# Gate projection of a gated linear-attention layer in four column groups, with gates summed on VectorE

## The edit

The gate weights, padded with zeros from 8 to 32 columns, become the stationary operand, and the tokens of tile j move through column group j of TensorE (`tile_position`). The result holds 128 tokens on the columns, and tile and head on the partitions (32 for each tile, 8 of them used). The bias is loaded as a column for each of the four groups. ScalarE's two functions and VectorE's three operations now run over 128x128 values. VectorE then sums over the tokens of each half, adds both sums, and spreads the three sums with the identity over a 128x96 tile, which the same product with ones turns into the values for all partitions. The order of the three kinds changes from (first half, all, second half) to (first half, second half, all).

```diff
@@ -45,6 +45,7 @@
     assert D == P and DK == P and T == BANK and H == 2 * HB and NT == 4 and NSEQ % 2 == 0
     SCALE = 1.0 / float(np.sqrt(DK))
     NR = 2 * H
+    GR = P // NT
 
     with ExitStack() as ctx:
         def sb(name, shape, dt=F32):
@@ -66,7 +67,7 @@
         wo_in = sb("wo_in", [P, HW])
         wg_in = sb("wg_in", [H, D])
         ffn_in = sb("ffn_in", [P, 3, D])
-        bg_all = sb("bg_all", [P, H])
+        bg_col = sb("bg_col", [P, 1])
         gain_all = sb("gain_all", [P, 1])
         mu = sb("mu", [P, 2])
         one_minus_mu = sb("one_minus_mu", [P, 2])
@@ -79,7 +80,7 @@
         ident16 = sb("ident16", [P, P], BF16)
         all_ones = sb("all_ones", [P, P])
         woT = sb("woT", [P, H, D])
-        small_wT = sb("small_wT", [P, 3 * D + H])
+        small_wT = sb("small_wT", [P, 3 * D + GR])
         w_hi = sb("w_hi", [P, 3 * HW], F32R)
         w_lo = sb("w_lo", [P, 3 * HW], F32R)
         a_hi = sb("a_hi", [P, HW], F32R)
@@ -109,9 +110,11 @@
         ffn = sb("ffn", [P, T])
         f_exp = sb("f_exp", [P, T])
         g_act = pair("g_act", [P, T])
-        zb = sb("zb", [P, NT, H])
-        z_neg = sb("z_neg", [P, NT, H])
-        z_l1p = sb("z_l1p", [P, NT, H])
+        zb = sb("zb", [P, P])
+        z_neg = sb("z_neg", [P, P])
+        z_l1p = sb("z_l1p", [P, P])
+        z_log = sb("z_log", [P, P])
+        z_sums = sb("z_sums", [P, 3])
         log_g = sb("log_g", [P, 3, NT, H])
         decay = pair("decay", [P, 2, NT, H])
         q_decay = pair("q_decay", [P, NT, H, 2])
@@ -179,6 +182,8 @@
         zneg_ready = sem("zneg_ready")
         zexp_done = sem("zexp_done")
         zl1p_ready = sem("zl1p_ready")
+        zlog_ready = sem("zlog_ready")
+        zsums_ready = sem("zsums_ready")
         logg_ready = sem("logg_ready")
         gates_filled = sem("gates_filled")
         decay_ready = sem("decay_ready")
@@ -291,7 +296,9 @@
             sp.dma_start(wg_in[:, :], Wg).then_inc(small_loaded, 16)
             for n, w in enumerate((Wr, Wkf, Wvf)):
                 sp.dma_start(ffn_in[:, n, :], w).then_inc(small_loaded, 16)
-            sp.dma_start(bg_all[:, :], bg.partition_broadcast(P)).then_inc(small_loaded, 16)
+            sp.wait_ge(small_ready, 1)
+            for j in range(NT):
+                sp.dma_start(bg_col[j * GR:j * GR + H, :], bg.rearrange("(p o) -> p o", o=1)).then_inc(small_loaded, 16)
             sp.dma_start(wq_in, Wq.rearrange("(h e) c -> e h c", h=H)).then_inc(wq_loaded, 16)
             sp.dma_start(wk_in, Wk.rearrange("(h e) c -> e h c", h=H)).then_inc(wk_loaded, 16)
             sp.dma_start(gain_all[:, :], gain.partition_broadcast(P)).then_inc(small_loaded, 16)
@@ -333,7 +340,7 @@
         V_BEFORE_EXP = (0, 1, 3)
         DVE_MASKS = (1, 2, 3)
         PE_MASKS = tuple(j for j in range(NT) if j not in DVE_MASKS)
-        NSMALL = 16 * 8
+        NSMALL = 16 * (7 + NT)
         GAINED = (5, 6)
 
 
@@ -377,8 +384,9 @@
             def z_stage(s, par):
                 pe.wait_ge(xhi_ready, s + 1)
                 for j in range(NT):
-                    last = pe.matmul(MI[:, j * H:(j + 1) * H], xT[par][:, 1 + j * P:1 + (j + 1) * P],
-                                     small_wT[:, 3 * D:3 * D + H], start=True, stop=True)
+                    last = pe.matmul(MI[j * GR:(j + 1) * GR, 0:P], small_wT[:, 3 * D:3 * D + GR],
+                                     xT[par][:, 1 + j * P:1 + (j + 1) * P], start=True, stop=True,
+                                     tile_position=(0, j * GR))
                 last.then_inc(z_filled, 1)
 
             def gate_stage(s):
@@ -642,16 +650,16 @@
 
             def gate_log_stage(s):
                 act.wait_ge(zneg_ready, s + 1)
-                act.activation(z_l1p[:, :, :], z_neg[:, :, :], ACT.Exp).then_inc(zexp_done, 1)
+                act.activation(z_l1p[:, :], z_neg[:, :], ACT.Exp).then_inc(zexp_done, 1)
                 act.wait_ge(zexp_done, s + 1)
-                act.activation(z_l1p[:, :, :], z_l1p[:, :, :], ACT.Ln, bias=1.0).then_inc(zl1p_ready, 1)
+                act.activation(z_l1p[:, :], z_l1p[:, :], ACT.Ln, bias=1.0).then_inc(zl1p_ready, 1)
 
             def decay_stage(s, par):
                 act.wait_ge(gates_filled, s + 1)
                 n = NT * H
                 act.activation(q_decay[par][:, :, :, 1], MI[:, 0:n].rearrange("p (j h) -> p j h", j=NT), ACT.Exp)
-                act.activation(decay[par][:, 0, :, :].rearrange("p j h -> p (j h)"), MI[:, n:2 * n], ACT.Exp)
-                act.activation(decay[par][0:CH, 1, :, :].rearrange("p j h -> p (j h)"), MI[0:CH, 2 * n:3 * n],
+                act.activation(decay[par][:, 0, :, :].rearrange("p j h -> p (j h)"), MI[:, 2 * n:3 * n], ACT.Exp)
+                act.activation(decay[par][0:CH, 1, :, :].rearrange("p j h -> p (j h)"), MI[0:CH, n:2 * n],
                                ACT.Exp).then_inc(decay_ready, 1)
 
             def r_stage(s):
@@ -793,6 +801,8 @@
 
         @block.vector
         def _(dve):
+            dve.memset(bg_col[:, :], 0.0)
+            dve.memset(small_wT[:, 3 * D + H:3 * D + GR], 0.0)
             dve.memset(eps[:, 0:1], LN_EPS)
             dve.memset(eps[:, 1:2], RMS_EPS).then_inc(small_ready, 1)
             for b in range(2):
@@ -829,19 +839,26 @@
 
             def z_stage(s):
                 dve.wait_ge(z_filled, s + 1)
-                dve.tensor_tensor(zb[:, :, :], MI[:, 0:NT * H].rearrange("p (j h) -> p j h", j=NT),
-                                  bg_all[:, :].rearrange("p (o h) -> p o h", o=1).broadcast_to([P, NT, H]), ALU.add)\
-                    .then_inc(zb_done, 1)
+                dve.tensor_scalar(zb[:, :], MI[:, 0:P], bg_col[:, 0:1], None, ALU.add).then_inc(zb_done, 1)
                 dve.wait_ge(zb_done, s + 1)
-                dve.scalar_tensor_tensor(z_neg[:, :, :], zb[:, :, :], -1.0, zb[:, :, :], ALU.mult, ALU.min)\
+                dve.scalar_tensor_tensor(z_neg[:, :], zb[:, :], -1.0, zb[:, :], ALU.mult, ALU.min)\
                     .then_inc(zneg_ready, 1)
 
             def gate_stage(s):
                 dve.wait_ge(zl1p_ready, s + 1)
-                for kind, rows in ((0, slice(0, CH)), (1, slice(0, P)), (2, slice(CH, P))):
-                    last = dve.scalar_tensor_tensor(log_g[rows, kind, :, :], zb[rows, :, :], 0.0, z_l1p[rows, :, :],
-                                                    ALU.min, ALU.subtract)
-                last.then_inc(logg_ready, 1)
+                dve.scalar_tensor_tensor(z_log[:, :], zb[:, :], 0.0, z_l1p[:, :], ALU.min, ALU.subtract)\
+                    .then_inc(zlog_ready, 1)
+                dve.wait_ge(zlog_ready, s + 1)
+                dve.tensor_reduce(z_sums[:, 0:2], z_log[:, :].rearrange("p (a t) -> p a t", a=2), AX.X, ALU.add)\
+                    .then_inc(zsums_ready, 1)
+                dve.wait_ge(zsums_ready, s * 2 + 1)
+                dve.tensor_tensor(z_sums[:, 2:3], z_sums[:, 0:1], z_sums[:, 1:2], ALU.add).then_inc(zsums_ready, 1)
+                dve.wait_ge(zsums_ready, s * 2 + 2)
+                dve.tensor_tensor(
+                    log_g[:, :, :, :],
+                    ident[:, :].rearrange("p (o j r) -> p o j r", o=1, r=GR)[:, :, :, 0:H].broadcast_to([P, 3, NT, H]),
+                    z_sums[:, :].rearrange("p (k o q) -> p k o q", o=1, q=1).broadcast_to([P, 3, NT, H]),
+                    ALU.mult).then_inc(logg_ready, 1)
 
             HALF = T // 2
 
@@ -878,7 +895,7 @@
                         last = dve.tensor_tensor(split_dst(n, False), SETUP[n % 4], split_dst(n, True).bitcast(F32),
                                                  ALU.subtract)
                 elif n == 0:
-                    last = dve.tensor_copy(small_wT[:, :], SETUP[n % 4][:, 0:3 * D + H])
+                    last = dve.tensor_copy(small_wT[:, 0:3 * D + H], SETUP[n % 4][:, 0:3 * D + H])
                 else:
                     last = dve.tensor_copy(woT[:, (n - 7) * HB:(n - 6) * HB, :].rearrange("p h d -> p (h d)"),
                                            SETUP[n % 4])
@@ -898,7 +915,6 @@
             norm_stats(0, 0, 16)
             shift_stage(0)
 
-            dve.memset(log_g[:, :, :, :], 0.0)
             for b in range(2):
                 dve.memset(q_decay[b][:, :, :, 0], 1.0)
                 dve.memset(decay[b][CH:P, 1, :, :], 1.0)
```

## The computation

```python
xn = layernorm(x)                                     # (16, 512, 128)
q, k, v = (xn @ W.T per head, 8 heads of 128)
g = sigmoid(xn @ Wg.T + bg)                           # (16, 512, 8) -> per head
q, k = rms_norm(q) * qk_gain, rms_norm(k)
# chunks of C = 64 tokens
y_in = softmax(mask(q k^T / sqrt(128))) v             # inside a chunk
kv = k^T v
gamma = exp(sum(log(g), over the 64 tokens of a chunk))
# over the chunks: y_cross = q @ state; state = state * gamma + kv
s = (y_in + y_cross) @ Wo.T
f = sigmoid(xr @ Wr.T) * (relu(xk @ Wk.T)**2 @ Wv.T)   # xr, xk mix a token with the one before
out = x + s * silu(f)
```

## Where the time went without the edit

| | before |
|---|---|
| median of 3 runs | 980.67 us (980.35 to 983.02) |
| the profiled execution: time, span | 983.5 us, 981.7 us |
| TensorE matmul busy (PE) | 921.4 us, 94% |
| TensorE weight load busy (PEld) | 781.4 us, 80% |
| VectorE busy (DVE) | 866.2 us, 88% |
| ScalarE busy (ACT) | 745.7 us, 76% |
| GpSimd busy (POOL) | 602.1 us, 61% |
| mean granted TensorE clock | 0.994 |
| chain that ended last, by engine | PE 54%, DVE 26%, ACT 10%, issue 3%, DMA 3%, POOL 2% |

### One profiled run, no edit

One profiled execution on the slowest core, in us unless ns is written; L12 is line 12 of the kernel. 1 busy time (PEld: TensorE's weight loads), 2 busy tenths in 40 slices (PEclk: granted clock), 3 DMA queues, 4 the chain that ended last, 5 costly groups with the idle time before them and its releaser, 6 DMA issues.

```text
span 981.7 us, 17942 instructions
## 1 busy us (share of the span) xinstructions
PE 921.4 (94%) x5820; PEld 781.4 (80%) x5820; DVE 866.2 (88%) x1368; ACT 745.7 (76%) x3113; POOL 602.1 (61%) x511
## 2 busy tenths in 40 slices
PE   5899999999999999999999999999999999999995
PEld 4688887887878888887887887788787887888785
DVE  4399898988989899898989989899998989989895
ACT  5787878778787887878788787877878788787761
POOL 1275674856567485675757567485665757567482
PEclk9999999999999999999999999999999999999997
DMA  4132222223132132222213222132313213212220
GB/s 115 44 108 87 77 87 97 66 87 119 45 119 87 50 115 87 82 82 108 91 51 120 79 84 87 45 119 87 119 44 109 98 44 120 86 66 87 87 101 19
DMA packets 40988, 83.67 MB, mean 85 GB/s; under 512 B 3512, under 2 KB 32576, under 8 KB 32704
## 3 DMA queue, kind: packets, MB, share of 16 engines
q1 hardware_dynamic: 40896, 82.53, 23.5%
HBM read 77.80 MB, written 4.72 MB: 84 GB/s over the span
## 4 chain that ended last, share of the span: by engine, by line
PE 54%; DVE 26%; ACT 10%; issue 3%; DMA 3%; POOL 2%; SPq 1%; POOLq 0%; ACTq 0%; DVEq 0%
PE PJ L412 24%; PE OUT L454 9%; PE SC L551 6%; PE OUT L462 6%; DVE r_sig L851 5%; PE SC L442 5%; ACT vp L695 3%; DVE p_q L935 3%; POOL att L1109 2%; DVE total L983 2%; DVE own L976 2%; ACT xn L611 2%; ACT wqk_in L681 2%; DVE woT L891 2%; DMA factors<-factors_hbm 2%
## 5 line engine op out<-in xcount | busy, mean ns | idle before, releaser
L681 ACT ACTIVATE wqk_in<-PJ 128x128 f32<-128x128 f32 x1024 | 271.2, 297 | 13.0 <-PE PJ L412 11.2
L681 ACT ACTIVATION_READ_ACCUMULATOR wqk_in<-PJ 128x1 f32 x1024 | 232.2, 229 | 0.0
L1109 POOL TENSOR_TENSOR att<-own,inv_total 64x512 f32<-64x512 f32 x64 | 94.9, 1483 | 187.9 <-DVE inv_total L985 187.9
L412 PE MATMUL PJ<-w_hi,xT_hi 128*128 128x512 f32 x384 | 180.7, 471 | 14.0 <-ACT vp L695 12.7
L412 PE MATMUL PJ<-w_lo,xT_hi 128*128 128x512 f32 x384 | 151.9, 396 | 0.0
L412 PE MATMUL PJ<-w_hi,xT_lo 128*128 128x512 f32 x384 | 151.8, 395 | 0.0
L935 DVE TENSOR_TENSOR p_q<-p_raw,factors 128x512 f32<-128x512 f32 x128 | 127.8, 1038 | 23.6 <-DMA factors<-factors_hbm 23.3
L1076 POOL TENSOR_TENSOR wo_in<-p_q,q_decay 128x512 f32<-128x512 f32 x96 | 126.8, 1340 | 34.3 <-DVE p_q L935 34.3
L1087 POOL TENSOR_TENSOR v_lo<-wv_in,v_hi 128x512 fp32r<-128x512 f32 x96 | 124.4, 1315 | 19.2 <-ACT v_hi L633 19.2
L551 PEld LDWEIGHTS SC<-xT,p_q 128*128 128x128 f32 x1024 | 124.5, 192 | 9.9 <-DVE p_q L935 3.8
L454 PEld LDWEIGHTS OUT<-vp,attT 128*128 128x128 f32 x1024 | 126.9, 196 | 6.3 <-issue 0.8
(11 more groups left out here) (144 smaller groups left out, 1941.1 us busy)
## 6 DMA issues: line engine op xcount, KB each, us to landing
factors<-factors_hbm SPq DMA_DIRECT2D x64, 1024.0 KB, 4.5
xs<-in_x SPq DMA_DIRECT2D x16, 256.0 KB, 5.0
y<-in_x SPq DMA_DIRECT2D x16, 256.0 KB, 2.7
out<-y SPq DMA_DIRECT2D x16, 256.0 KB, 2.3
factors_hbm<-factorsT SPq DMA_DIRECT2D x64, 8.0 KB, 1.3
wqk_in<-in_Wq SPq DMA_DIRECT2D x1, 512.0 KB, 4.6
wqk_in<-in_Wk SPq DMA_DIRECT2D x1, 512.0 KB, 5.7
wo_in<-in_Wo SPq DMA_DIRECT2D x1, 512.0 KB, 4.4
```

What stands on the lines that cost most here:

```text
L412: last = pe.matmul(pb[:, :], lhsT, rhs, start=(i == 0), stop=(i == len(hi_lo_pairs) - 1))
L681: last = act.activation(squared[:, k * HB + i, :], PJ[k % 2][:, i * D:(i + 1) * D], ACT.Square, accum_out=ssq[b][:, k * HB + i:k * HB + i ...
L1109: pool.tensor_tensor(att[b][CH:P, :, CH:P], own[b][CH:P, :, :], inv_total[b][CH:P, :].rearrange("p (h o) -> p h o", o=1) .broadcast_to([CH ...
```

## Timing with the edit

Change in run time: +1.7%.

| | before | after |
|---|---|---|
| median | 981.85 us (980.35 to 984.75, 4 runs) | 999.59 us (997.21 to 1002.6, 4 runs) |
| ratio, 95% interval | | 1.0167 (1.0145 to 1.019) |
| the profiled execution, span | 981.7 us | 1000.8 us |
| TensorE busy | 921.4 us | 916.6 us |
| VectorE busy | 866.2 us | 885.7 us |

The change made the kernel slower by 1.7%, 17.7 us. From the start of one sequence's gate sum to the next, 58.49 us before became 59.84 us after (315.62 to 374.11, and 323.45 to 383.29, by the starts of the product with the ones). That is 1.35 us for this sequence; over the 14 steps between the 15 sequences' gate work the mean went from 58.58 to 59.85 us, 1.27 us each.

The account below looks back on a forecast made before the run. TensorE was taken to pace the kernel around the gate work, with VectorE running back to back there. 980.7 + 4.5 (0.3 us per sequence) + 1.4 (setup) = 986.6, lowered to 986.0 us; range 977.0 to 991.0 us.

Parts of the forecast that it names:

- What paces the stretch: Gate work, from one tile's turn to the end of the next tiles: TensorE paces it, gate passes taking 0.79 us.
- The gain of the column groups: TensorE's eight gate passes: 0.3 us instead of 0.79, about 0.5 us freed per sequence, mostly given back at ScalarE's copies.
- the two operations on the projection become 0.2 us longer together: VectorE, on the gate projection: with 128 columns, maximum and exponential come 0.2 us later, and ScalarE already waits there.
- The longer gate chain: VectorE's three gate operations of 0.51 us become four, about 1.1 us with hand-overs; the sums come 0.8 us later.
- The wait of TensorE for GpSimd's product `att`: At the turn: GpSimd's product would end at 845.7 instead of 844.90, the turn begins at 845.73, then TensorE waits.
- The setup: Three more transfers ahead of the small inputs, 0.47 us each, with TensorE waiting for the last input: 1.4 us more.
- The sum: Whole kernel: 980.7 + 4.5 (0.3 us more per sequence) + 1.4 (setup) = 986.6, leaned down to 986.0 us.

## Review

### Why the prediction was wrong

Main cause of the measured outcome: an addition on VectorE that the diff does not touch (`f_exp` plus one, 128x512) took 1.50 us in all 15 full sequences, where it had taken 0.41 us in 12 and 1.27 us in three. The widened operation in front of it (`z_neg`, minus the absolute value of the gate logits) ended 0.15 us after GpSimd's running product, no longer 0.05 us, and GpSimd's next product went ahead of the addition. The exponential of tile 2 then came 1.3 us later, ScalarE's copies of the value projection (`vp`) with it, and TensorE waited 1.62 us there instead of 0.19. With only the operation in front put back to 32 columns the changed kernel took 982.2 us, where the kernel before took 983.4; with only that operation widened to 128 columns the kernel before took 1002.2 us instead of 983.4.

- **What paces the stretch: half right.** The prediction said that TensorE paces it, with ScalarE's exponential already waiting for VectorE. That tie was there: the chain of waits ran through TensorE, and left out alone, the 0.41 us addition brought nothing (ratio 0.9988, 0.997 to 1.0005). So a delay of VectorE ahead of that exponential had almost no slack: 1.3 us there made the sequence 1.35 us longer.
- **The gain of the column groups: right in size.** Predicted 0.5 us for each sequence; the eight passes took 0.43 instead of 0.96 us, and with the addition left out their part of the chain of waits was 0.44 us shorter (0.35 instead of 0.79). None of it reached the end of the changed kernel. Even with the addition left out it shortened the way from the turn to the value copies by 0.15 us only, since other steps that TensorE takes there grew by nearly as much.
- **The step that failed: "the two operations on the projection become 0.2 us longer together", so the exponential comes 0.2 us later.** The two are the bias addition and `z_neg`. The size was not the trouble. The bias addition went from 0.18 to 0.34 us, the other operation from 0.81 to 0.75, so together 0.1 us more. But each was costed by its columns alone, and the addition behind them was taken as unchanged, though in these traces its duration goes with what GpSimd does. That addition grew by 1.09 us in this sequence. The stretch from VectorE's product `p_q` behind the turn to the exponential grew by 1.29 us (11.63 to 12.92): 0.16 for the bias, -0.06 for `z_neg`, 1.09 for the addition, 0.47 for the mask addition, which now fell together with GpSimd's product on the state, and -0.34 for the subtraction of the maximum, which hardly did any more. The trace of the kernel before had the warning: `z_neg` on 32 columns took 0.81 us in 12 sequences and 0.19 in three, and the addition behind it 0.41 us in the 12 and 1.27 in the three.
- **The longer gate chain: right in length, wrong in effect.** The three operations that form the logarithms' sums became four, 1.0 us instead of 0.51, where 1.1 was predicted. The wait of TensorE for GpSimd's product `att` that was to follow did not come: 21.9 us in all before and after. With operations of 0.8 us put in front of these three, the kernel before took 3.9 us more in all (ratio 1.0041, 1.0026 to 1.0056).
- **The setup: right in kind.** Predicted 1.4 us, from 0.47 us for each of three more loads; the four loads of the bias took 1.34 us to issue where one took 0.43, so 0.30 us each. The loads held TensorE's first transposes of weights back by 0.92 us (10.37 to 11.29), and the first product with the ones came 1.7 us later (17.8 to 19.5), gate chain included. No run changed the setup alone.
- **The sum.** The prediction gave 0.3 us for each sequence and 986.0 us in all, with a range up to 991; 1.35 us were measured, and 999.6 us. Those 0.3 us were taken, not worked out: by the prediction's own times GpSimd's product would end at 845.7 us and the turn begin at 845.73. Of the measured loss of 17.7 us it had 5.3. The direction was right, but by luck: with `z_neg` put back to 32 columns the rest of the change made the kernel no slower (982.2 us beside 983.4, ratio 0.9989, 0.9976 to 1.0002).

The Trainium skill, in "SBUF — State Buffer", section "SBUF: two separate sides", describes a pair of SBUF ports that VectorE and GpSimd share: a VectorE operation that uses the second port (a fast two-port mode, or two SBUF inputs while GpSimd's operation reads SBUF) and a GpSimd operation exclude each other for the whole of an instruction, and whoever starts first has it. The traces agree. The fast 0.41 us addition and the two-input `z_neg` stretch when GpSimd runs; the bias addition out of PSUM (0.34 us) and the one-input reciprocal (1.75 us) keep their durations beside it. The exclusion also works the other way: the first half of GpSimd's next product took 1.56 us in the kernel before and 1.27 us there with the addition left out; in the changed kernel it took 1.32 us with the addition and without. The recorded starts do not show who had the ports: in the kernel before GpSimd's stands 0.01 us ahead of the addition's, and it was GpSimd's product that was held. The durations show it.

Without GpSimd beside it `z_neg` took 0.19 us over 32 columns and 0.29 us over 128, and by the same 0.10 us it ended later after GpSimd's product. In the traces of both kernels and of the runs with the width of `z_neg` or the gate chain changed, the addition took 0.41 us in every sequence in which `z_neg` ended 0.05 us after GpSimd's product, and 1.27 to 1.51 us in every one in which it ended 0.10 to 0.24 us after it.

Left open: that this gap decides the order is read from the time stamps; shown by runs is that the width of the one operation does. No run tried widths between 32 and 128 columns to find where the order turns.

### What to carry to other kernels

When two engines exclude each other by the instruction, cost a widened operation not only by its own columns but by who gets the next slot: look at the operation behind it, and at its spread of durations in the trace. An operation that shows two durations (0.41 and 1.27 us here) is a warning that a small shift will choose between them. Where two engines are tied at one wait, a gain on the first can be lost there, and a delay on the second counts once it exceeds the small slack. Here even with VectorE's addition left out, only 0.15 of the 0.44 us that TensorE's passes gave on the chain was left, as its next steps took longer.

### What the runs showed of the hardware that was not expected

- A VectorE operation with two SBUF inputs over 32 columns took 0.81 us when it started 0.77 us before the end of GpSimd's product, and 0.19 us when it started under 0.1 us before that end or with GpSimd idle.
- Four times the columns made that operation 0.1 us longer (0.81 to 0.92 in the kernel before), and the next one 1.09 us longer (0.41 to 1.50).
- Eight passes in column groups with 32 stationary columns took 0.43 us, against 0.96 us for eight passes that each loaded 128 columns to move 8.
